# Stream 1's last expert round closed on GpSimd instead of VectorE

### What is the reference?

```python
for j in range(2):                       # two rounds
    residual = xf
    ...
    z = combined + share_out             # 6 routed experts and 2 shared ones
    y = residual + z
    y = y * jax.lax.rsqrt(jnp.mean(y * y, axis=-1, keepdims=True) + EPS) * norm_w[j]
    xf = y
...
x = _layernorm(x + _L0_ffn_ref(x, ...), axis=-1)
```

```python
out = (e1 * aa + e2 * vv) / (e1 * bb + e2)      # numerator over denominator of the recurrence
rwkv = sr * wkv(time_decay[l], time_first[l], k, v)
x = x + jnp.einsum('bto,co->btc', rwkv, Wo[l])
```

### What does the change do?

GpSimd gets a `rounds_joined` of its own for stream 1: it multiplies the four rows by their root, then by the norm's weights, then adds `xa`, with a new signal `pool_rows` behind each of the three steps. VectorE's `rounds_joined(1, ...)` only waits for the third and takes the variances. In the first slot of a later pair it stands behind `numerators` and ahead of `gated`, and the wait for `rows_out` stands behind `gated`, ahead of `rows_added`. After the last pair VectorE waits for GpSimd in the same way. Stream 0 is closed on VectorE as before, with its own count in place of the second `x_new`.

```diff
@@ -432,6 +432,21 @@
                         nc.gpsimd.tensor_tensor(rstd[s][:, :], veps[s][:, :], HALF[:, :], ALU.pow).then_inc(
                             sig["rstd"][s], 1)
 
+                    def rounds_joined(s):
+
+                        pool.wait_ge(sig["rstd"][s], past("rstd", p + 1) - 1)
+                        for b in range(ROWS):
+                            last = nc.gpsimd.tensor_scalar(x[s][:, b, :], x[s][:, b, :], rstd[s][:, b:b + 1], None,
+                                                           ALU.mult)
+                        last.then_inc(sig["pool_rows"][s], 1)
+                        pool.wait_ge(sig["pool_rows"][s], past("pool_rows", p) + 1)
+                        row = ROWB[:, ROW_NORM + P:ROW_NORM + 2 * P].unsqueeze(1).broadcast_to([P, ROWS, P])
+                        nc.gpsimd.tensor_tensor(x[s][:, :, :], x[s][:, :, :], row, ALU.mult).then_inc(
+                            sig["pool_rows"][s], 1)
+                        pool.wait_ge(sig["pool_rows"][s], past("pool_rows", p) + 2)
+                        nc.gpsimd.tensor_tensor(x[s][:, :, :], x[s][:, :, :], xa[s][:, :, :], ALU.add).then_inc(
+                            sig["pool_rows"][s], 1)
+
                     def rows_out(s):
 
                         pool.wait_ge(sig["rstd"][s], past("rstd", p + 1))
@@ -467,6 +482,7 @@
                     if p < PAIRS - 1:
                         root(0)
                     root(1)
+                    rounds_joined(1)
                     root(1)
                     rows_out(1)
 
@@ -992,7 +1008,7 @@
                 steps[:] = [0, 0]
                 for p in range(PAIRS):
                     norms = [0, 0]
-                    added, compares = [0, 0], [0, 0]
+                    added, compares, joined = [0, 0], [0, 0], [0, 0]
 
                     def need(s, n):
                         dve.wait_ge(dve_own[s], n)
@@ -1136,12 +1152,18 @@
                             last = nc.vector.scalar_tensor_tensor(
                                 x[s][:, b, :], x[s][:, b, :], rstd[s][:, b:b + 1],
                                 ROWB[:, ROW_NORM + j * P:ROW_NORM + (j + 1) * P], ALU.mult, ALU.mult)
-                        last.then_inc(sig["x_new"][s], 1)
+                        if j == 0:
+                            last.then_inc(sig["x_new"][s], 1)
+                        else:
+                            joined[s] = done(s, last)
 
                     def rounds_joined(s, p):
-                        dve.wait_ge(sig["x_new"][s], past("x_new", p) + ROUNDS)
-                        need(s, done(s, nc.vector.tensor_tensor(x[s][:, :, :], x[s][:, :, :], xa[s][:, :, :],
-                                                                ALU.add)))
+                        if s:
+                            dve.wait_ge(sig["pool_rows"][s], past("pool_rows", p + 1))
+                        else:
+                            need(s, joined[s])
+                            need(s, done(s, nc.vector.tensor_tensor(x[s][:, :, :], x[s][:, :, :], xa[s][:, :, :],
+                                                                    ALU.add)))
                         variances(s, x, EPS)
 
                     for time_mix, channel_mix in slots(p):
@@ -1156,9 +1178,6 @@
                             if p and m == 0:
                                 dve.wait_ge(sig["stored"][c], past("stored", p))
                             normed(c, xn, x).then_inc(sig["xn"][c], 1)
-                            if p and (c, m) == (0, 0):
-                                round_normed(1, 1, p - 1)
-                                rounds_joined(1, p - 1)
                             if not time_mix:
                                 normed(0, xa, x).then_inc(sig["xn"][0], 1)
                         if channel_mix:
@@ -1169,9 +1188,12 @@
                         if time_mix:
 
                             arguments(p, s, l)
+                            n_cv = numerators(p, s, l)
+                            if p and (s, l) == (1, 0):
+                                rounds_joined(1, p - 1)
+                            gated(p, s, l, n_cv)
                             if p and (s, l) == (1, 0):
                                 dve.wait_ge(sig["rows_out"][1], past("rows_out", p))
-                            gated(p, s, l, numerators(p, s, l))
                         if time_mix:
                             rows_added(p, s, l)
                         if channel_mix:
@@ -1342,7 +1364,6 @@
                         rows_added(p + 1, 0, 0)
                     variances(1, x, RMS_EPS, rms=True)
                     if p == PAIRS - 1:
-                        round_normed(1, 1, p)
                         rounds_joined(1, p)
         nc.all_engine_barrier(sems_to_clear=range(used[0].num, used[-1].num + 1))
```

More of the change, by code:

```diff
@@ L70 @@
     "z_part", "z_added", "z_done",
-    "next_var", "next_rstd", "x1_ready", "ahead_xn", "rows_out", "first_xn",
+    "next_var", "next_rstd", "x1_ready", "ahead_xn", "rows_out", "pool_rows", "first_xn",
 ]
@@ L76 @@
     {name: 16 for name in ("x_loaded", "ctx_loaded", "stored")}, bias_loaded=32,
-    **{name: 2 * LAYERS + 2 + ROUNDS for name in ("var", "rstd")}, xn=2 * LAYERS + 1, rows_out=1,
+    **{name: 2 * LAYERS + 2 + ROUNDS for name in ("var", "rstd")}, xn=2 * LAYERS + 1, x_new=1, rows_out=1, pool_rows=3,
     **{name: 2 * LAYERS + 1 + ROUNDS for name in ("xT", "h")},
@@ L85 @@
     **{name: ROWS for name in ("s_ready", "s_max", "mT", "mT_out", "st_ready", "probs", "pv", "heads_out")},
-    **{name: ROUNDS for name in ("x_new", "gate", "gate_max", "gate_exp", "w_split", "wT", "wT_out", "z_done")},
+    **{name: ROUNDS for name in ("gate", "gate_max", "gate_exp", "w_split", "wT", "wT_out", "z_done")},
     **{name: ROUNDS * UNITS for name in ("up", "h_out", "g_ready", "silu", "t_out", "z_part")},
```

### What did one profiled run look like?

The page is one execution under the profiler, slowest core; times in us unless marked ns, Lnnn a source line. Parts: engine busy times, 40 slices in busy tenths (PEclk is TensorE's granted clock), DMA queues, the critical chain, the costliest instruction groups (busy, mean ns, idle before and its releaser), DMA issues.

```text
span 1535.0 us, 25098 instructions
## 1 busy us (share of the span) xinstructions
PE 1332.5 (87%) x9968; PEld 945.0 (62%) x9968; DVE 1063.6 (69%) x2882; ACT 789.7 (51%) x1179; POOL 222.1 (14%) x228
## 2 busy tenths in 40 slices
PE   0899987899889998889979999788997999878995
PEld 0667765656557666666647667565655677656663
DVE  4777864478787776358877778447778778644676
ACT  3555653455455655355636645535555546534662
POOL 3001000042121010004321010003412010000003
PEclk9999999999989998899989999999998999979998
DMA  4000000000000000000000000000000000000000
GB/s 175 0 1 1 1 8 22 2 1 1 7 21 1 1 0 28 2 2 1 1 7 22 1 1 8 21 2 1 1 8 21 1 1 1 8 8 2 1 1 15
DMA packets 13681, 15.67 MB, mean 10 GB/s; under 512 B 2158, under 2 KB 10748, under 8 KB 13436
## 3 DMA queue, kind: packets, MB, share of 16 engines
q1 hardware_dynamic: 12508, 8.82, 1.9%
q10 hardware_dynamic: 1056, 5.24, 0.9%
HBM read 11.97 MB, written 2.10 MB: 9 GB/s over the span
## 4 chain that ended last, share of the span: by engine, by line
PE 47%; DVE 34%; ACT 11%; POOL 3%; issue 3%; DVEq 0%; POOLq 0%
PE ps L488 15%; PE ps L483 10%; DVE stats L1003 4%; ACT kf L913 4%; PE ps L493 4%; DVE xn L1023 4%; PE ps L494 4%; DVE sa L1105 2%; DVE sbb L1094 2%; PE ps L607 2%; ACT L834 2%; POOL rstd L432 2%; PE ps L478 2%; PE ps L596 2%; PE ps L611 2%
## 5 line engine op out<-in xcount | busy, mean ns | idle before, releaser
L432 POOL TENSOR_TENSOR rstd<-veps,HALF 128x4 f32<-128x4 f32 x96 | 105.2, 1096 | 1227.5 <-DVE veps L1015 1066.0
L499 PE MATMUL ps<-CONST 128*128 128x128 f32 x1552 | 191.9, 281 | 0.0
L499 PEld LDWEIGHTS ps<-CONST 128*128 128x128 f32 x1552 | 187.0, 198 | 1.7 <-issue 1.5
L797 ACT ACTIVATE hp<-ps,VECS 128x512 f32<-128x512 f32 x64 | 49.7, 777 | 262.7 <-PE ps L478 262.7
L488 PE MATMUL ps<-mr,WE 128*128 128x512 f32 x256 | 132.9, 601 | 2.7 <-ACT mr L937 2.7
L1055 DVE TENSOR_REDUCE smax<-ps 128x16 f32<-128x2048 f32 x32 | 73.3, 2291 | 86.1 <-PE ps L573 86.1
L483 PE MATMUL ps<-W,kf 128*128 128x128 f32 x1024 | 125.2, 275 | 0.0
L488 PE MATMUL ps<-mk,W 128*128 128x512 f32 x256 | 120.6, 616 | 4.6 <-DVE mk L1038 4.6
L483 PEld LDWEIGHTS ps<-W,kf 128*128 128x128 f32 x1024 | 119.5, 192 | 3.0 <-issue 3.0
L1276 DVE SCALAR_TENSOR_TENSOR x<-ps,gt,x 128x128 f32<-128x128 f32 x352 | 98.9, 343 | 16.1 <-PE ps L483 15.9
L493 PE MATMUL ps<-hp,W 128*128 128x512 f32 x192 | 106.4, 637 | 0.9 <-ACT hp L797 0.9
(11 more groups left out here) (172 smaller groups left out, 2622.6 us busy)
## 6 DMA issues: line engine op xcount, KB each, us to landing
W<-wl ACTq DMA_DIRECT2D x4, 832.0 KB, 5.5
x<-xs SPq DMA_DIRECT2D x8, 256.0 KB, 3.3
ctxs<-ctxT SPq DMA_DIRECT2D x8, 256.0 KB, 3.1
kf<-bias_rows SPq DMA_DIRECT2D x8, 256.0 KB, 2.6
out<-xn SPq DMA_DIRECT2D x8, 256.0 KB, 2.3
WE<-we ACTq DMA_DIRECT2D x1, 1536.0 KB, 9.1
ROWB<-rows SPq DMA_DIRECT2D x1, 268.0 KB, 5.4
kf<-wx ACTq DMA_DIRECT2D x1, 192.0 KB, 7.7
```

Source lines behind the costliest of these rows:

```text
L432: nc.gpsimd.tensor_tensor(rstd[s][:, :], veps[s][:, :], HALF[:, :], ALU.pow).then_inc(sig["rstd"][s], 1)
L499: nc.tensor.matmul(ps[s][:, bank, 0:P], IDENT, IDENT, start=True, stop=True)
```

### How fast was the old version?

| | before |
|---|---|
| median of 3 runs | 1535.5 us |
| the profiled execution | 1536.8 us |
| its span | 1535.0 us |
| TensorE matmuls busy | 1332.5 us (87%) |
| VectorE busy | 1063.6 us (69%) |
| ScalarE busy | 789.7 us (51%) |
| GpSimd busy | 222.1 us (14%) |
| chain of waits that ended last | TensorE 47%, VectorE 34%, ScalarE 11%, GpSimd 3%, issue 3% |

### Did it help?

Change in run time: +0.71%.

The changed kernel took 1546.47 us, the median of 4 runs (1544.71 to 1549.19), against 1536.2 us before (4 runs): a ratio of 1.0071 with a 95% interval of 1.0056 to 1.0086. It is slower by about 10.3 us.

What follows compares the result with a forecast made beforehand. The bound was taken to be a chain through VectorE at each border between pairs, waiting for ScalarE's kp. Three times 1.9 us (5.7) plus 4.0 us at the end made 9.7 us: 1545.2 us, range 1541.0 to 1549.0.

Steps and rivals of the forecast that it cites:

- 5.7 us for three borders: At each border between pairs, the first addition onto x starts later, say 1.9 us, three times.
- 4.0 us for the end: After the last pair, GpSimd's rows, weights and addition take about 5.9 us for VectorE's 1.86, with nothing covering them.
- Both mechanisms: Borders: variances on the chain delay the addition onto x, 5.7 us; end: GpSimd's uncovered arithmetic, 4.0 us.
- the 1.86 us that VectorE no longer spends on the round: Stream 1's last round at each border: the time taken from VectorE turns into idle time before kp.
- the later addition: The addition onto x at each border, started at 444.18 before: 1.3 to 2.4 us later, say 1.9.
- the later of two limits: At each border, the addition onto x must wait for the later of the gating path and the output rows.
- 446.0 to 446.6 for the output rows: First border: rows out ready near 446.6, or 446.0 where GpSimd is less disturbed.
- the gating's alone: Border: the gating path alone would move the addition onto x by 1.3 us.
- the full sum from its rows: First border: variances and root 3.1 us, xn 4.23, 7.33 in all behind numerators ending about 439.3; rows out near 446.6.
- the gain of the numerators: At each border, numerators start at most 0.54 us earlier, the whole idle time before cv, and probably 0.2 us.
- the border term: The three borders' share of the forecast loss: the addition onto x 1.9 us later each, 5.7 us.

### Why was the prediction right?

The main cause of the 10.3 us: the step that takes stream 1's variances moved to a place on the chain (between the numerators and the gating) at each of three borders between pairs. Its root and output rows on GpSimd hang on it, and the first addition onto x must wait for these rows. From the start of the numerators to this addition each border took 10.11 us instead of 7.65. A border is counted here from GpSimd's root of stream 1's mean squares to the fourth root behind it; the three together grew by 6.67 us. With only the place changed, and all arithmetic on VectorE, the stretch was 10.11 us again, the borders cost 6.46 us and the kernel took 1545.19 us against 1538.41. The second cause is the end of the program, where nothing runs beside GpSimd's arithmetic: alone it cost 3.37 us in the trace and 3.2 us in time.

- The prediction, 1545.2 us within 1541.0 to 1549.0, was made of 5.7 us for three borders and 4.0 us for the end. Measured were 6.67 and 3.35 us. Both mechanisms held. That the sum came within 0.6 us of the measured difference (9.7 against 10.3) is luck in part, as the two errors had opposite signs.
- It said that nothing would be won from the 1.86 us that VectorE no longer spends on the round, since VectorE would only wait longer for kp, ScalarE's copy of TensorE's key product. This held: VectorE stood idle 2.02 us a little earlier (ahead of dh, for ScalarE's hp), and with the round on VectorE again it still had 1.75 us left before kp came.
- It put the later addition at 1.3 to 2.4 us for each border, say 1.9. Measured were 1.89, 1.51 and 2.57 us, 5.97 in all against its 5.7. Its sum and its choice do not fit together. By its own rule, the later of two limits, and its own 446.0 to 446.6 for the output rows, the range would have been 1.8 to 2.4; the lower end of 1.3 is the gating's alone, which it had ruled out, and the full sum from its rows is 2.4. That sum was the better one: it gave 7.33 us from the variances to the end of the output rows, and 7.15 were measured (439.29 to 446.44). Within these GpSimd's rows took 3.59 us instead of 4.23, and its root 1.89 instead of 1.38.
- It put the gain of the numerators at probably 0.2 us. They started 0.57 and 0.95 us sooner at the first two borders and 0.11 us later at the third, which is most of the spread over the borders. At the first border it follows kp, and kp follows TensorE's clock in the products before it: the second half of the first of them took 1.28 us, against 1.92 before the change. So it is not won from VectorE's work.
- It left out TensorE. The later gating lengthened TensorE's pause from 0.54 to 2.29 us at the first border, and the projection behind it (the eight matmuls that read the gating's result) took 1.96 us in place of 1.16. This did not delay the addition: the projection ended 0.2, 0.5 and 1.0 us ahead of the output rows at the three borders, and with the pause filled and the clock held the addition came 19.83 us behind the root, against 19.84. What it cost is 0.70 us behind the addition, at the first two borders, where stream 0's matmuls behind the projection ended later, and this is most of the 0.97 us that the border term lacked. With the pause filled it was gone. Where the output rows were ready in time, TensorE became the limit, and only 1.8 of the 6.65 us came back.
- The end was put at 4.0 us, from rows at 0.8 to 0.9 us and two steps of 1.39, 5.9 in all; these prices add up to 6.0 to 6.4. Measured were 5.04 us for the three steps. The multiplication by the root alone, without a subtraction, took 2.36 us for four, 0.59 each, and the two other steps took 1.26 each with VectorE idle. That term was 0.65 us too large: prices of a longer instruction and of steps beside a busy VectorE were used for shorter ones that ran alone.
- VectorE's own slowing was left out: its mix (mk) took 1.64 us and its scan (pp) 2.13 beside GpSimd's two steps with two tensors each, against 0.75 and 1.36. It fell into time that VectorE had anyway: with and without GpSimd's arithmetic the stretch from the numerators to the addition was 10.11 us.

What stays open: the profiled execution of the changed kernel, the slowest of its four, is 12.4 us longer than that of before, 2.4 more than borders and end. The stretches between the borders held 2.0 us of it (968.23 against 966.25). The kernel with only the end given back to VectorE, whose borders are the same, took 968.25 us there, and both had the granted clock at 0.66 in one stretch of 5 us where before had 1.00. The rows, before and then after, of the stretches 710 to 715 us (busy time and instructions of each engine, granted clock, DMA share, GB/s):

```profile
710.00:715.00 5.00, 5.00 (x26) 3.24 (x25) 3.51 (x15) 2.70 (x5) 4.36 (x4) 1.00 0.00 0
```

```profile
710.00:715.00 5.00, 5.00 (x16) 2.83 (x15) 4.43 (x21) 1.38 (x2) 2.03 (x2) 0.66 0.00 0
```

In the kernel with only the place changed, one such stretch had 0.72, and the time between borders was 960.81 us. The kernel with GpSimd's arithmetic at the end alone differs from the kernel before only there, yet took 3.84 us more up to the first border and 2.56 us less between borders. So 2.4 us is within what these parts vary by without a change, and was not isolated.

### What carries over to other kernels?

Work that is taken off a busy engine is worth only the wait that ends there last: look for what the engine waits for right behind it, here ScalarE's kp. When a step is moved, price also what its consumers need it for. Where the variances stood, they, the root and the output rows took 7.3 us and were done 7.7 us before the addition that needed them (436.50 and 444.18); in the new place this addition waited for them at every border. And the end of a program, with no other work beside it, is a bad place to give arithmetic to the slower engine.

### What did the runs show of the hardware?

VectorE's instructions beside GpSimd's steps with two tensors took up to 2.2 times as long: the mix (mk), recorded from 430.48, overlapped GpSimd's step of 430.23 to 431.58 and took 1.64 us instead of 0.75, and the scan (pp), from 432.21, overlapped the step of 431.65 to 433.25 and took 2.13 instead of 1.23 to 1.36. GpSimd's own steps grew as well, to 1.35 and 1.60 us from 1.26 alone, though they had started first. GpSimd's root of 128 by 4 took 1.89 us beside VectorE's scan in the new place, and 1.03 alone.

The Trainium skill, page "SBUF — State Buffer", section "Summary: rules for kernel authors", says that when VectorE has two SBUF inputs while GpSimd reads SBUF, the second one to issue "fully blocks" until the first is done. The trace agrees in the main: from the end of each GpSimd step the mix and the scan still needed 0.54 and 1.09 us, most of their undisturbed 0.75 and 1.23.

A step with two tensors of 128 by 512 took 1.26 us on GpSimd and 0.69 on VectorE, 1.8 times. The Trainium skill, page "GPSIMD Engine Reference", section "Engine selection", puts GpSimd at about twice slower for operations with two inputs, which agrees, and calls one input roughly line-rate. The latter does not hold at this size: four multiplications of 128 by 128 took 2.36 us on GpSimd, while VectorE's four norms of the same shape, with two operations each, took 1.12.

TensorE's granted clock fell behind the pause ahead of the projection in all seven borders, over four kernels, in which this pause was 2.06 to 2.39 us, but not at the same moment: with the variances ahead of the numerators, the projection behind 2.39 us took 2.07 us, while that behind 2.06 us took 1.16 and only the sixteen matmuls behind it (stream 0's features) ran slower (granted clock 0.63 over 820 to 823). Behind pauses of 1.86 and 1.87 us both outcomes were seen: these sixteen matmuls took 1.95 us at the changed kernel's third border, and 3.16 us at the first border with only the place changed.
